# ScalarE's queue carries the broadcast loads of a merged gather stage, and two of its steps move to other chunks

**Profiler page.** One profiled execution on the slowest core, in us unless ns is written; L12 is line 12 of the kernel. 1 busy time (PEld: TensorE's weight loads), 2 busy tenths in 40 slices (PEclk: granted clock), 3 DMA queues, 4 the chain that ended last, 5 costly groups with the idle time before them and its releaser, 6 DMA issues. The chain is left out here.

```text
span 2208.3 us, 37446 instructions
## 1 busy us (share of the span) xinstructions
PE 1458.8 (66%) x6652; PEld 824.0 (37%) x6652; DVE 1465.2 (66%) x4166; ACT 619.3 (28%) x1336; POOL 1067.8 (48%) x1066
## 2 busy tenths in 40 slices
PE   2873566566566665888302888842788777887896
PEld 0321333333333334666301655521333333343453
DVE  4976435444543445999798889897656666556387
ACT  1751444444444440000202555520000000000243
POOL 3001766666766770000001888842777777777000
PEclk9995777777767885555655999985888989887798
DMA  5513777777767647999001777743333333334201
GB/s 115 149 58 102 270 254 278 256 250 264 266 247 242 262 151 239 340 338 325 1 0 51 212 216 217 216 134 106 105 105 105 105 105 105 105 105 100 34 25 35
DMA packets 248938, 363.81 MB, mean 165 GB/s; under 512 B 62423, under 2 KB 192240, under 8 KB 248804
## 3 DMA queue, kind: packets, MB, share of 16 engines
q1 hardware_dynamic: 162004, 175.44, 25.9%
q0 software_dynamic: 53248, 156.99, 21.0%
q10 hardware_dynamic: 33552, 29.84, 4.3%
HBM read 243.85 MB, written 124.89 MB: 167 GB/s over the span
## 5 line engine op out<-in xcount | busy, mean ns | idle before, releaser
L1179 POOL DMA_INDIRECT rows<-exchange_row,exchange_idx x416 | 421.2, 1012 | 222.8 <-ACT exchange_row L1088 132.3
L1865 POOL DMA_INDIRECT neighbours_nbr<-h_rows,src_of x416 | 395.2, 950 | 179.4 <-PE neighbours_nb_ps L1902 66.4
L1675 POOL TENSOR_TENSOR attend_msg<-attend_val,scores_or_h 128x512 f32<-128x512 f32 x208 | 213.6, 1061 | 413.4 <-DMA attend_val<-rows 401.3
L1902 PE MATMUL neighbours_nb_ps<-neighbours_nbr,neighbours_oh 128*128 128x272 f32 x832 | 298.3, 470 | 110.2 <-DMA neighbours_nbr<-h_rows,src_of 48.2
L1164 PE MATMUL exchange_psV<-tab,exchange_hot 128*128 x1248 | 331.9, 391 | 0.0
L1088 ACT ACTIVATE exchange_row<-exchange_psV 128x512 f32<-128x512 f32 x416 | 235.1, 598 | 261.4 <-PE exchange_psV L1164 247.0
L1954 DVE TENSOR_TENSOR acc<-acc,neighbours_nb_ps 128x272 f32 x416 | 179.6, 432 | 168.5 <-PE neighbours_nb_ps L1902 167.6
L1721 PE MATMUL attend_att_ps<-attend_msg,attend_oh 128*128 128x272 f32 x832 | 220.4, 417 | 46.0 <-DVE acc L1754 26.8
L1902 PEld LDWEIGHTS neighbours_nb_ps<-neighbours_nbr,neighbours_oh 128*128 128x128 f32 x832 | 150.1, 209 | 242.0 <-DVE neighbours_nbr L1940 189.6
L1402 PE MATMUL scores_psQ<-tab,scores_hot 128*128 x1248 | 179.4, 283 | 65.6 <-DVE scores_hot L1412 36.8
L1721 PEld LDWEIGHTS attend_att_ps<-attend_msg,attend_oh 128*128 128x128 f32 x832 | 141.7, 190 | 124.5 <-DVE acc L1754 85.1
(11 more groups left out here) (330 smaller groups left out, 1975.0 us busy)
## 6 DMA issues: line engine op xcount, KB each, us to landing
attend_val<-rows SPq DMA_DIRECT2D x416, 128.0 KB, 2.4
scores_kq<-rows ACTq DMA_DIRECT2D x208, 128.0 KB
scores_kq<-rows SPq DMA_DIRECT2D x208, 128.0 KB, 3.8
scores_hot<-slotT SPq DMA_DIRECT2D x26, 512.0 KB
scores_or_h<-loT SPq DMA_DIRECT2D x25, 512.0 KB
scores_or_h<-keyT SPq DMA_DIRECT2D x25, 512.0 KB, 7.1
exchange_hot<-loD SPq DMA_DIRECT2D x24, 512.0 KB, 9.1
exchange_rec_in<-planes SPq DMA_DIRECT2D x416, 2.0 KB
```

Source lines behind the costliest of these rows:

```text
L1179: pool.indirect_dma_start(out=s.rows, out_offset=bass.IndirectOffsetOnAxis(ap=idx[:, j // G % 4, j % G:j % G + 1], axis=0), in_=row[:, j % ...
L1675: pool.tensor_tensor(msg[:, half, q:q + 2, 0:DIM].rearrange("p g (h d) -> p g h d", h=H), val[:, group, q:q + 2, :].rearrange("p g (h d) - ...
L1865: pool.indirect_dma_start(out=nbr[j % TWO][:, 0:DIM], out_offset=None, in_=s.h_dram, in_offset=bass.IndirectOffsetOnAxis(ap=s.src_of[:, j: ...
L1902: pe.matmul(ps[q % 4][:, 0:LW], oh[:, half, q, :], nbr[half * G + q][:, :], start=True, stop=True).then_inc(summed, 1)
```

**Starting point.**

| what | value |
|---|---|
| measured time, median of 3 | 2207.67 us (2205.97 to 2208.33) |
| the profiled execution's own time | 2210.01 us |
| its span in the trace | 2208.3 us |
| PE / DVE / ACT / POOL busy, share of the span | 66% / 66% / 28% / 48% |
| matmuls of this stage (L1164), first and last start | 212.3 and 810.2 us |

**Task.**

```python
def _L0_gnn_ref(x, edge_index, edge_attr, ...):
    qkv = x @ Wqkv + bqkv
    s, t = (edge_index[0], edge_index[1])
    qe = q[s] * SCALE + (edge_attr @ Wq_rpe + bq_rpe)
    ke = k[t] + (edge_attr @ Wk_rpe + bk_rpe)
    attn = _segment_softmax(einsum('ehd,ehd->eh', qe, ke), s, n)
    return segment_sum(v[t] * attn, s, num_segments=n)

def _L1_gnn_ref(h, relvectors, ..., edge_src, edge_dst, edge_rel):
    red = segment_sum(h[edge_src] + relvectors[edge_rel], edge_dst)
    return _gru_cell(red, h, w_ih, w_hh, b_ih, b_hh)

x = _layernorm(x + _L0_gnn_ref(x, stack([src, dst]), edge_attr_18, ...))
x = _layernorm(x + _L1_gnn_ref(x, ..., src, dst, edge_type_16))
```

**Patch.** The loads for batches 3 and on (counts from 4, columns from 2) leave SyncE's queue and are issued by ScalarE between its copies: the `loT` load at chunk 1 of a batch, counts and keys at chunk 8, the columns at chunk 12. ScalarE's copy of the table (`place`) moves from chunk 0 to chunk 3, and TensorE's lookup (`look`) from chunk 6 to chunk 10. SyncE keeps the stores and the record loads. The waits on semaphores in each load stay as they were.

```diff
--- before.py
+++ after.py
@@ -989,35 +989,37 @@
         width = lambda n: min(BATCH, E - n * BATCH)
         attr_sent = lambda n: 16 * sum(6 if m % 4 == 0 and m else 3 for m in range(n % 4, n + 1, 4))
 
+        def load_counts(engine, n):
+            if n >= 3:
+                engine.wait_ge(filled, n - 2)
+            engine.dma_start(cnt[:, n % 3, :, :].rearrange("p c h -> p (c h)"), s.counts[n]).then_inc(cnt_in[n % 3], 16)
+
+        def load_low(engine, n):
+            if n >= 2:
+                engine.wait_ge(looked, n - 1)
+            engine.dma_start(flat(LT[n % 2]), s.loT[None, n * BATCH:(n + 1) * BATCH].to_broadcast([P, BATCH])).then_inc(lob_in[n % 2], 16)
+
+        def load_key(engine, n):
+            if n >= 2:
+                engine.wait_ge(compared, (n - 1) * K)
+            engine.dma_start(flat(keyb[n % 2]), s.keyT[None, n * BATCH:(n + 1) * BATCH].to_broadcast([P, BATCH])).then_inc(key_in[n % 2], 16)
+
+        def load_columns(engine, n):
+            if n >= 4:
+                done_with(engine, n - 4)
+            to, of = slice(n % 4 * BATCH, n % 4 * BATCH + width(n)), slice(n * BATCH, n * BATCH + width(n))
+            engine.dma_start(hot[:, to], s.loD[None, of].to_broadcast([P, width(n)])).then_inc(lod_in[n % 4], 16)
+            if n == 0:
+                engine.wait_ge(ones_set, 1)
+            for a, b in ((0, 3), (3, 5), (5, 6)):
+                engine.dma_start(A6T[a * RP:b * RP, to], s.attrs3[0:(b - a) * RP, of]).then_inc(attr_in[n % 4], 16)
+                if n % 4 == 0 and n:
+                    engine.dma_start(A6T[a * RP:b * RP, WRAP:], s.attrs3[0:(b - a) * RP, of.start:of.start + P]).then_inc(attr_in[n % 4], 16)
+
         with nc.Block() as block:
             @block.sync
             def _(sp):
                 first = [sp.alloc_register(f"first{q}") for q in range(G)]
-
-                def load_counts(n):
-                    if n >= 3:
-                        sp.wait_ge(filled, n - 2)
-                    sp.dma_start(cnt[:, n % 3, :, :].rearrange("p c h -> p (c h)"), s.counts[n]).then_inc(cnt_in[n % 3], 16)
-
-                def load_batch(n):
-                    if n >= 2:
-                        sp.wait_ge(looked, n - 1)
-                    sp.dma_start(flat(LT[n % 2]), s.loT[None, n * BATCH:(n + 1) * BATCH].to_broadcast([P, BATCH])).then_inc(lob_in[n % 2], 16)
-                    if n >= 2:
-                        sp.wait_ge(compared, (n - 1) * K)
-                    sp.dma_start(flat(keyb[n % 2]), s.keyT[None, n * BATCH:(n + 1) * BATCH].to_broadcast([P, BATCH])).then_inc(key_in[n % 2], 16)
-
-                def load_columns(n):
-                    if n >= 4:
-                        done_with(sp, n - 4)
-                    to, of = slice(n % 4 * BATCH, n % 4 * BATCH + width(n)), slice(n * BATCH, n * BATCH + width(n))
-                    sp.dma_start(hot[:, to], s.loD[None, of].to_broadcast([P, width(n)])).then_inc(lod_in[n % 4], 16)
-                    if n == 0:
-                        sp.wait_ge(ones_set, 1)
-                    for a, b in ((0, 3), (3, 5), (5, 6)):
-                        sp.dma_start(A6T[a * RP:b * RP, to], s.attrs3[0:(b - a) * RP, of]).then_inc(attr_in[n % 4], 16)
-                        if n % 4 == 0 and n:
-                            sp.dma_start(A6T[a * RP:b * RP, WRAP:], s.attrs3[0:(b - a) * RP, of.start:of.start + P]).then_inc(attr_in[n % 4], 16)
 
                 def store(n):
                     sp.wait_ge(ranked, n + 1)
@@ -1034,29 +1036,26 @@
                         at = sp.snap(first[q], min_val=0, max_val=E)
                         sp.dma_start(rec[4 * q:4 * q + 4, g % 4, :], s.planes[:, bass.ds(at, P)]).then_inc(rec_in[g % 4], 16)
 
-                load_counts(0)
-                load_batch(0)
-                load_counts(1)
-                load_batch(1)
-                load_counts(2)
-                load_columns(0)
+                load_counts(sp, 0)
+                load_low(sp, 0)
+                load_key(sp, 0)
+                load_counts(sp, 1)
+                load_low(sp, 1)
+                load_key(sp, 1)
+                load_counts(sp, 2)
+                load_columns(sp, 0)
                 store(0)
                 for g in range(PER):
                     load_records(g)
-                load_batch(2)
-                load_counts(3)
-                load_columns(1)
+                load_low(sp, 2)
+                load_key(sp, 2)
+                load_counts(sp, 3)
+                load_columns(sp, 1)
                 for n in range(NG8 // PER):
                     if n + 1 < NB:
                         store(n + 1)
                     for g in range((n + 1) * PER, min((n + 2) * PER, NG8)):
                         load_records(g)
-                    if n + 4 < NB:
-                        load_counts(n + 4)
-                    if n + 3 < NB:
-                        load_batch(n + 3)
-                    if n + 2 < NB:
-                        load_columns(n + 2)
                 sp.wait_ge(slot_made, 1)
                 sp.dma_start(s.slotT.rearrange("(a i e) -> i a e", a=4, e=P), slotT.rearrange("p (a e) -> p a e", a=4)).then_inc(slot_out, 16)
                 sp.wait_ge(slot_out, 16)
@@ -1081,8 +1080,17 @@
                 place(0)
                 place(1)
                 for j in range(J):
-                    if j % (BATCH // P) == 0 and j // (BATCH // P) + 2 < NB:
-                        place(j // (BATCH // P) + 2)
+                    n, at = j // (BATCH // P), j % (BATCH // P)
+                    if at == 1 and n + 3 < NB:
+                        load_low(act, n + 3)
+                    if at == 3 and n + 2 < NB:
+                        place(n + 2)
+                    if at == 8 and n + 4 < NB:
+                        load_counts(act, n + 4)
+                    if at == 8 and n + 3 < NB:
+                        load_key(act, n + 3)
+                    if at == 12 and n + 2 < NB:
+                        load_columns(act, n + 2)
                     act.wait_ge(fetched, j + 1)
                     slot_free(act, j)
                     act.activation(row[:, j % RING, :], psV[j % 4][:, :], ACT.Copy).then_inc(evicted, 1)
@@ -1136,7 +1144,7 @@
                     if q == 0:
                         pe.load(tile, s.tile_of[1][0:1, j:j + G])
                         pe.load(off, s.off_of[0:1, j:j + G])
-                    if at == 6 and n + 2 < NB:
+                    if at == 10 and n + 2 < NB:
                         look(n + 2)
                     if at in (8, 12) and PER * (n + 1) + (at - 8) // 4 < NG8:
                         turn(PER * (n + 1) + (at - 8) // 4)
```

**Outcome.** The kernel now needs 2.7% less time.

The kernel after took 2149.22 us (median; 2146.43 to 2152.02) against 2206.82 us of the kernel before on the same chip: ratio 0.9734, 95% interval 0.9720 to 0.9749, so 57.6 us faster. The profiled execution took 2152.02 us, with a span of 2150.2 us, 58.1 us less than before.

The account below looks back on a forecast made before the run. SyncE's 24.2 us loop bounds the merged stage, then GpSimd at 21 us a batch; scatters from 1.515 to about 1.34 us over some 320 chunks save 56 us, taken as 52, giving 2156 us, range 2138 to 2185.

Parts of the forecast that it names:

- a loop through SyncE sets the batch: Merged stage: store, record loads, low-key load, scan and rank form one loop, 24.2 us for 16 chunks; GpSimd's scatters follow it.
- some 18 us of the loop are left once the low-key load is out of the way: Merged-stage loop after the change: about 4.5 + 5.1 + 8.4 us plus small steps, below what GpSimd needs.
- GpSimd's scatters are the next limit: Merged stage: 21 us a batch; from 1.515 to about 1.34 us a scatter over some 320 chunks saves 56 us.
- 4 us for crowded transfers: Merged stage: allowance for transfers crowding more, by which the saving was taken as 52 us instead of 56 us.
- the 76.9 us put down to waiting for ScalarE's rows: GpSimd in the merged stage: 76.9 us of 400 us, over 264 scatters, read as waiting for ScalarE's rows.
- ScalarE has room for the issues: ScalarE, merged stage: about seven issues of 0.42 us, 2.9 us a batch, fit, as it was busy 50% in the fast end.
- the rival of some 2280 us: Issues and semaphore waits delay ScalarE's evictions, GpSimd starves: 2.9 us atop an unbroken 24.2 us loop, 25 times; slower 0.07.
- ScalarE's wait for the scan should go: ScalarE, merged stage: its 3.91 us wait for the scan in one batch vanishes once ScalarE issues the low-key load.

**Why the prediction was right, and which step of it was too simple.**

The main cause of the measured 57.6 us: in the kernel before, the stage ran at the pace of a loop through SyncE's single DMA queue, 24.2 us for 16 chunks. The change takes the loads out of this queue, and the batch falls to GpSimd's own pace, 21.3 us. Two things had to leave the queue, and either of them, left there, keeps the batch above that pace. One is the low-key load behind the store of the ranks and the 16 record loads: with this load alone put back there, the kernel took 2182.02 us, 33 us more than the kernel after. The other is the large loads ahead of the store, the columns above all: with the low-key load alone moved and the rest left on SyncE, the kernel took 2183.7 us, 34 us more than the kernel after, and SyncE waited 10.4 us on average for the 8 KB store. With the columns in that kernel cut to a sixteenth, at the same number of issues, this wait was 2.5 us and the kernel took 2148.89 us.

- **That a loop through SyncE sets the batch: right.** The prediction read it from one batch: store, record loads, then the low-key load, for which VectorE stood idle, then scan and rank. With that load alone moved, the batch fell from 24.2 to 23.0 us; with only the copy of the table and the lookup moved, which leaves the loop as it was, the kernel took 2212.63 us against 2208.75 us for the kernel before on that chip.
- **That some 18 us of the loop are left once the low-key load is out of the way: this step failed.** The prediction counted scan and rank at 4.5 us, the store at 5.1 us and the records at 8.4 us, and gave the other loads on the queue no part in it. Moved alone, the load brought only 25 us, and what was left was another loop: in one batch 2.5 us of issues, 12.6 us for the store and 8.0 us of record loads, 23.1 us, in which SyncE never waited for a rank. The term that was mis-sized is the store. It was taken as a fixed 5.1 us from its issue to the first record load, but it depends on the loads ahead of it: from the issue of a column load to the first record load there were 14.47 us in a batch of the kernel before and 14.20 us in one with the low-key load alone moved, though the store was issued 9.3 us behind the column load in the one and 1.6 us behind it in the other. The forecast of the whole change held because the change moves those loads too. As the prediction had no term for them, that part was luck.
- **That GpSimd's scatters are the next limit: right.** Forecast 1.34 us from scatter to scatter, measured 400 / 301 = 1.329 us; forecast saving 56 us less 4 us for crowded transfers, measured 57.6 us. The 4 us were not needed: with 14% fewer bytes a batch the kernel after took 2148.92 us, unchanged. One reading was too large: of the 76.9 us put down to waiting for ScalarE's rows, 82 times 0.3 us, about 25 us, are the gap that stands between two scatters in any case.
- **That ScalarE has room for the issues: right.** GpSimd waits at most 0.3 us for a row, and the rival of some 2280 us, with the issues' 2.9 us a batch on top of an unbroken loop, did not come about.
- **That ScalarE's wait for the scan should go: it went, but was worth nothing by itself.** Moving the loads removes it: with the copy and the lookup at their old places and all loads moved, ScalarE did not wait for the scan in the middle of the stage, and the kernel took 2150.06 us. The later copy and lookup alone cut it from 51.2 to 5.7 us in a window of 400 us and gave 2212.63 us, no gain. These waits were slack that the loop left, not a cause.

The Trainium skill, "DMA: Bandwidth & Descriptors", section "Queues, rings and completion order", says that SyncE's and ScalarE's transfers use separate rings on the same engines, that each ring is consumed in order, and that an engine goes round between the rings with work. The trace fits the order within a ring: the records came 14.47 and 14.20 us behind the column load, however late the store was issued. Between the queues, the wait for the store was 10.4 us with the large loads on its own queue and 6.5 us with them on the other, and with narrow columns on the other queue it was 2.6 us, so the delay did not end with the move to the other queue. The Trainium skill, "DMA: Bandwidth & Descriptors", section "Issuing engines are not separate DMA queues", expects only the sequencer's issue time from spreading transfers over issuers. The runs do not settle this: the wait for the store, which is not issue time, fell as well, but the keys also went out earlier.

What stays open: how much of the fall from 10.4 to 6.5 us comes from the separate queue and how much from the earlier keys, which in the kernel after are issued 6.4 us ahead of the store on average instead of 2.7 us; and whether moving only the issues, at full bytes, would have done. By the batch above it would leave 12.6 + 8.0 = 20.6 us, an estimate just under GpSimd's 21.3 us. None of this sets the time of the kernel after, where GpSimd does.

**What to carry to other kernels.**

A small transfer that the next step waits for does not belong right behind large prefetches: look in the queue's waits for the small transfer's time to land, and move the large ones to the queue of an engine with room. When one member of a loop is taken out, the others do not keep their times: a store that used to come late, when the loads ahead of it were nearly through, now came early and waited for them instead, 10.4 us in place of 4.3 us. And work out first which engine is the next floor: GpSimd's pace set the gain here, at 2149.22 us with the loads moved and at 2148.89 us with one load moved and the columns narrow.

**What the runs showed of the hardware that was not expected.**

The wait for an 8 KB store went from 2.5 us to 10.4 us with the bytes of the column loads ahead of it on its queue, at the same order and number of issues; it was also issued closer behind them, 2.2 us instead of 6.6 us on average. With those loads on ScalarE's queue the wait still fell from 6.5 to 2.6 us when their bytes were cut, so a small transfer is held up by large ones on another queue too. GpSimd's pace of scatters hardly knew the load of the transfer engines: 1.02 us for one and 0.30 us between two, at 86% and at 73% of their time busy. The Trainium skill, "Perfetto Trace Analysis", section "DMA Instruction — SWDGE (GPSIMD)", says that such an instruction's span ends when its descriptors are written and not when the data has moved; these two windows fit it, but are no test of it by themselves.
